# Masked keys of one attention block: built by GpSimd products from a stacked tile in SBUF, in four pieces per head block, in place of a copy through DRAM

### What is the reference?

```python
Q = split_heads(q @ W_q + b_q)              # 16 heads of 8
K = split_heads(k @ W_k + b_k)              # 120 keys for each sequence
V = split_heads(v @ W_v + b_v)
scores = jnp.einsum('bhqd,bhkd->bhqk', Q, K) / math.sqrt(D_K)
scores = jnp.where(mask == 0, jnp.float32(-1000000000.0), scores)
attn = jax.nn.softmax(scores, axis=-1)
out = jnp.einsum('bhqk,bhkd->bhqd', attn, V)
return out.reshape(B, S, D) @ W_o + b_o     # then the residual, and the router of the experts
```

### Which lines change?

`place_keys` and the DRAM tensor are gone. The block uses `stack_terms` and `masked_keys` as the other blocks do, but each head block's product is cut in four pieces, one for each sequence, and GpSimd's order for a group is: low part of the keys, product 0, 3 scatters, low part of the queries, product 1, 2 scatters, product 2, 2 scatters, product 3, 3 scatters. The reordering of weights and biases and the zeroing of KM[1] at the start are gone too. The first group's products are cut as well. Parts that only drop the semaphores and the helpers `dims_first`, `reorder` and `parts_free` are left out below.

```diff
+    PIECES = GB if route else 1
...
         def masked_keys(eng, v, g, par, units):
 
             at_least(eng, sc_ready, (g - 1) * S)
             for i in units:
                 eng.wait_ge(k3_in[i], 48 * (g + 1))
-                v.tensor_tensor(KM[par][:, i, :, :].rearrange("p b (j k) -> p b j k", k=KN),
-                                K3[:, i, :, :].unsqueeze(2).to_broadcast([TR, GB, 4, KN]),
-                                slots[:].unsqueeze(1).unsqueeze(3).to_broadcast([TR, GB, 4, KN]),
-                                ALU.mult).then_inc(km_ready[i], 1)
+                n = GB // PIECES
+                for b in range(0, GB, n):
+                    v.tensor_tensor(KM[par][:, i, b:b + n, :].rearrange("p b (j k) -> p b j k", k=KN),
+                                    K3[:, i, b:b + n, :].unsqueeze(2).to_broadcast([TR, n, 4, KN]),
+                                    slots[:].unsqueeze(1).unsqueeze(3).to_broadcast([TR, n, 4, KN]),
+                                    ALU.mult).then_inc(km_ready[i], 1)
...
-                sp.dma_start(PT[0][:, 0:D] if route else Wk[:], wk).then_inc(keys_first_in, 16)
+                sp.dma_start(Wk[:], wk).then_inc(keys_first_in, 16)
...
-                if route:
-                    dims_first(sp, 0, bq, weights_in)
...
                     for i in range(4):
-                        at_least(sp, km_ready[i], g)
+                        at_least(sp, km_ready[i], 4 * g if route else g)
...
-                def place_keys(g, par):
-
-                    sp.wait_ge(low_ready["k"], g + 1)
-                    for term, part in enumerate((HIGH, LOW, HIGH)):
-                        kept = R.keys.rearrange("(t q i f) -> t i q f", t=3, q=32, i=4)[term]
-                        sp.dma_start(kept, part["k"][:].bitcast(F32)).then_inc(keys_kept, 16)
-                    sp.wait_ge(keys_kept, 48 * g)
-                    if par == 1:
-                        sp.wait_ge(keys_empty, 1)
-                    at_least(sp, sc_ready, (g - 1) * S)
-                    of_head = R.keys.rearrange("(q j s k) -> j q s k", q=24, j=4, k=KN)
-                    for j in range(4):
-                        sp.dma_start(KM[par][j:TR:4, :, :, j * KN:(j + 1) * KN].bitcast(F32),
-                                     of_head[j]).then_inc(keys_in, 16)
...
-                        place_keys(g, g % 2)
-                        stack_queries(g, g % 2)
+                        stack_terms(g, g % 2)
...
                 def prepare(g, par):
                     low_part("k", g)
-                    if not route:
-                        masked_keys(pool, nc.gpsimd, g, par, (0,))
-                    scatter(g - 1, 4, 7)
+                    masked_keys(pool, nc.gpsimd, g, par, (0,))
+                    scatter(g - 1, 4, 3)
                     low_part("q", g)
-                    if not route:
-                        masked_keys(pool, nc.gpsimd, g, par, (1, 2, 3))
+                    masked_keys(pool, nc.gpsimd, g, par, (1,))
+                    scatter(g - 1, 11, 2)
+                    masked_keys(pool, nc.gpsimd, g, par, (2,))
+                    scatter(g - 1, 13, 2)
+                    masked_keys(pool, nc.gpsimd, g, par, (3,))
                     scatter(g - 1, 15, 3)
...
                 if route:
-                    nc.gpsimd.memset(KM[1][:].bitcast(F32), 0.0).then_inc(keys_empty, 1)
                     route.spares()
...
-                if route:
-                    reorder(Wk, 0)
...
                     if packed and j == 0:
-                        if not route or g == 0:
-                            pe.wait_ge(km_ready[i], g + 1)
-                        elif i == 0:
-                            pe.wait_ge(keys_in, 64 * g)
+                        pe.wait_ge(km_ready[i], PIECES * (g + 1))
                         pe.wait_ge(q3_in[i], 48 * (g + 1))
```

More of the change, by code:

```diff
@@ L677, in attention_phase @@
             q3_in = [sem(n_(f"q3_in{i}")) for i in range(4)]
-        if route:
-            keys_kept, keys_empty, keys_in = (sem(n_(s)) for s in ("keys_kept", "keys_empty", "keys_in"))
-            reordered = sem(n_("reordered"))
         sc_ready, mx_ready, sub_ready, exp_ready = (sem(n_(s)) for s in ("sc_ready", "mx_ready", "sub_ready", "exp_ready"))
@@ L683, in attention_phase @@
         rd_ready, ct_ready, o_done, x_added = (sem(n_(s)) for s in ("rd_ready", "ct_ready", "o_done", "x_added"))
-        n_first = 8 if route else 2 + (bk is not None)
+        n_first = 2 + (bk is not None)
         n_weights = 3 + sum(a is not None for a in (bq, bo, mask, causal, pad)) + (GB if bv is not None else 0)
-        n_weights += 3 * bool(route)
         n_weights += 2 * (ln is not None) + hepos
         n_prep = (bq is not None) + (pad is not None) + (5 if mask is not None else 0)
[L692 to L697, removed]
         def class_keys(pool, g, par):
@@ L708, in class_keys @@
                     ALU.mult).then_inc(km_ready[j], 1)
[L710 to L716, removed]
         def masked_keys(eng, v, g, par, units):
@@ L739, in ctx_load @@
                     sp.dma_start(CTX[par][:], I["ctxT"][:, bass.ds(g * GB, GB), :]).then_inc(ctx_in[par], 16)
-                sp.dma_start(PT[0][:, 0:D] if route else Wk[:], wk).then_inc(keys_first_in, 16)
-                if not route:
-                    if bk is not None:
-                        sp.dma_start(cols[:, 1:2], bk.rearrange("(p a) -> p a", a=1)).then_inc(keys_first_in, 16)
-                    sp.dma_start(slots[:], I["slots" if packed else "slot_classes"]).then_inc(keys_first_in, 16)
+                sp.dma_start(Wk[:], wk).then_inc(keys_first_in, 16)
+                if bk is not None:
+                    sp.dma_start(cols[:, 1:2], bk.rearrange("(p a) -> p a", a=1)).then_inc(keys_first_in, 16)
+                sp.dma_start(slots[:], I["slots" if packed else "slot_classes"]).then_inc(keys_first_in, 16)
                 if not own_keys:
                     ctx_load(0, 0)
-                for t, w in ((PT[0][:, D:2 * D] if route else Wq[:], wq), (Wv[:], wv), (Wo[:], wo)):
-                    sp.dma_start(t, w).then_inc(weights_in, 16)
-                if route:
-                    dims_first(sp, 0, bq, weights_in)
-                for c, v in ((0, None if route else bq),) + (((3, ln[0]), (4, ln[1])) if ln else ()):
+                for t, w in ((Wq, wq), (Wv, wv), (Wo, wo)):
+                    sp.dma_start(t[:], w).then_inc(weights_in, 16)
+                for c, v in ((0, bq),) + (((3, ln[0]), (4, ln[1])) if ln else ()):
                     if v is not None:
@@ L792, in stack_terms @@
                                          part["k"][32 * i:32 * i + 32, :].bitcast(F32)).then_inc(k3_in[i], 16)
[L793 to L798, removed]
-                def place_keys(g, par):
-                    sp.wait_ge(low_ready["k"], g + 1)
-                    for term, part in enumerate((HIGH, LOW, HIGH)):
-                        kept = R.keys.rearrange("(t q i f) -> t i q f", t=3, q=32, i=4)[term]
-                        sp.dma_start(kept, part["k"][:].bitcast(F32)).then_inc(keys_kept, 16)
-                    sp.wait_ge(keys_kept, 48 * g)
-                    if par == 1:
-                        sp.wait_ge(keys_empty, 1)
-                    at_least(sp, sc_ready, (g - 1) * S)
-                    of_head = R.keys.rearrange("(q j s k) -> j q s k", q=24, j=4, k=KN)
-                    for j in range(4):
-                        sp.dma_start(KM[par][j:TR:4, :, :, j * KN:(j + 1) * KN].bitcast(F32),
-                                     of_head[j]).then_inc(keys_in, 16)
-                def stack_queries(g, par):
                     sp.wait_ge(low_ready["q"], g + 1)
@@ L878, in low_part @@
                     src = QT[0][:] if step == "q" else KT[0][:].rearrange("p b k -> p (b k)")
-                    parts_free(pool, step, g)
+                    for i in range(4):
+                        at_least(pool, (k3_in if step == "k" else q3_in)[i], 48 * g)
                     pool.wait_ge(high_ready[step], g + 1)
@@ L1127, in high_part @@
                     act.wait_ge(ready[step], g + 1)
-                    parts_free(act, step, g)
+                    for i in range(4):
+                        at_least(act, (k3_in if step == "k" else q3_in)[i], 48 * g)
                     a.activation(HIGH[step][:], src, ACT.Copy).then_inc(high_ready[step], 1)
@@ L1203, in _ @@
                         at_least(act, prep, n_prep)
-                    if route and step == "ht":
-                        act.wait_ge(weights_in, 16 * n_weights)
-                        reorder(Wq, 1)
                     evict(step, 0, 0)
@@ L1363, in group @@
                             behind(g, s, par, False)
-                if route:
-                    pe.wait_ge(reordered, 1)
                 project(steps_of[0], 0, 0)
@@ L1373, in _ @@
                 for step in steps_of[1:]:
-                    if route and step == "q":
-                        pe.wait_ge(reordered, 2)
```

(1 more changed line is left out.)

### What does the profiler show before the change?

The page is one execution under the profiler, slowest core; times in us unless marked ns, Lnnn a source line. Parts: engine busy times, 40 slices in busy tenths (PEclk is TensorE's granted clock), DMA queues, the critical chain, the costliest instruction groups (busy, mean ns, idle before and its releaser), DMA issues. The chain is left out here.

```text
span 4035.9 us, 94365 instructions
## 1 busy us (share of the span) xinstructions
PE 3415.4 (85%) x31907; PEld 2476.8 (61%) x31907; DVE 3382.0 (84%) x6484; ACT 2374.1 (59%) x4442; POOL 1346.6 (33%) x876
## 2 busy tenths in 40 slices
PE   6983979999589699898388659999499998899999
PEld 3543646777467466666266537777366666677777
DVE  7888879999789798989655589998798897888888
ACT  2431647777267467776455437777576664566665
POOL 2210125555000102232434435554355552222222
PEclk9985979999599899999689869999699997899999
DMA  2001412222100133333211242221222222000000
GB/s 66 15 18 39 168 42 65 63 66 52 56 1 0 29 82 82 89 93 86 75 56 60 73 113 66 68 65 42 77 55 57 49 51 89 11 16 16 16 13 13
DMA packets 182176, 221.18 MB, mean 55 GB/s; under 512 B 59144, under 2 KB 131148, under 8 KB 178957
## 3 DMA queue, kind: packets, MB, share of 16 engines
q1 hardware_dynamic: 172277, 198.88, 18.0%
q0 software_dynamic: 8192, 16.92, 1.5%
q10 hardware_dynamic: 1432, 1.58, 0.2%
HBM read 64.15 MB, written 53.26 MB: 29 GB/s over the span
## 5 line engine op out<-in xcount | busy, mean ns | idle before, releaser
L1172 ACT ACTIVATE a_p<-a_p 128x480 f32<-128x480 f32 x832 | 501.5, 603 | 454.5 <-DVE a_p L996 447.0
L991 DVE TENSOR_REDUCE a_mx<-a_sc 128x4 f32<-128x480 f32 (+1 forms) x832 | 540.7, 650 | 80.0 <-PE a_sc L1282 56.5
L996 DVE TENSOR_TENSOR a_p<-a_sc,a_mx 128x480 f32<-128x480 f32 x832 | 531.8, 639 | 19.7 <-DVE a_mx L991 0.5
L1178 ACT ACTIVATE a_pt<-a_tp 120x512 f32<-120x512 f32 x832 | 484.9, 583 | 75.1 <-PE a_tp L1291 72.5
L1291 PE MATMUL a_tp<-ident,a_p 128*120 128x128 f32 x3328 | 507.5, 275 | 6.9 <-ACT a_pt L1178 6.9
L723 POOL TENSOR_TENSOR a_km<-a_k,a_slots 96x1920 fp32r<-96x1920 f32 x126 | 426.6, 3404 | 131.6 <-DMA a_k<-a_kh 131.6
L1291 PEld LDWEIGHTS a_tp<-ident,a_p 128*120 128x120 f32 x3328 | 405.4, 138 | 82.6 <-issue 33.9
L1276 PE MATMUL a_sc<-a_km,a_qr 96*128 96x480 f32 x768 | 395.9, 515 | 63.3 <-DVE a_p L996 47.3
L1315 PE MATMUL a_nd<-a_pt,a_vm 120*32 120x128 f32 x6656 | 297.5, 282 | 25.4 <-ACT a_pt L1178 25.0
L2276 ACT ACTIVATE f_s<-f_pu 128x512 f32<-128x512 f32 x256 | 153.3, 599 | 212.7 <-PE f_pv L1758 212.7
L1315 PE MATMUL a_nd<-a_pt,a_dm 120*32 120x128 f32 x6656 | 264.1, 273 | 0.0
(11 more groups left out here) (458 smaller groups left out, 8793.8 us busy)
## 6 DMA issues: line engine op xcount, KB each, us to landing
a_qr<-a_qh SPq DMA_DIRECT2D x372, 64.0 KB, 2.0
a_k<-a_kh SPq DMA_DIRECT2D x264, 60.0 KB, 2.0
a_ctx<-in_ctxT SPq DMA_DIRECT2D x64, 240.0 KB, 2.7
a_qr<-a_ql SPq DMA_DIRECT2D x186, 64.0 KB, 2.0
a_km<-stacked_keys SPq DMA_DIRECT2D x60, 180.0 KB
dispatched<-f_empty SPq DMA_DIRECT2D x8, 1040.0 KB, 20.0
f_xr<-dispatched SPq DMA_DIRECT2D x32, 260.0 KB, 2.6
chosen<-f_none SPq DMA_DIRECT2D x8, 1024.0 KB, 11.9
```

The lines of the kernel that those rows point to most:

```text
L991: v.tensor_reduce(mx[:], view, AX.X, ALU.max).then_inc(mx_ready, 1)
L996: v.tensor_tensor(PR[s % 4][:].rearrange("p (h k) -> p h k", k=k), view, mx[:].unsqueeze(2).to_broadcast([P, heads, k]), ALU.subtract).the ...
L1172: a.activation(PR[s % 4][:], PR[s % 4][:], ACT.Exp).then_inc(exp_ready, 1)
L1178: a.activation(PT[s % 4][0:KN, :], TP[s % 2][0:KN, :], ACT.Copy).then_inc(pt_ready, 1)
```

### What were the times without the change?

| what | value |
|---|---|
| time, median of 3 runs | 4040.15 us (4034.46 to 4044.07) |
| profiled execution: its own time | 4037.68 us |
| its span | 4035.9 us |
| TensorE busy, whole span | 3415.4 us (85%) |
| VectorE busy, whole span | 3382.0 us (84%) |
| ScalarE busy, whole span | 2374.1 us (59%) |
| GpSimd busy, whole span | 1346.6 us (33%) |
| block with the routing, 1600 to 1700 us: VectorE, TensorE, ScalarE, GpSimd busy | 91.55, 89.97, 69.38, 26.64 us |
| next attention block, 2500 to 2600 us: the same four | 91.64, 99.99, 73.42, 59.05 us |
| indirect transfers of the scatter, 1395 to 2000 us | median 0.968 us each on GpSimd, 2.3/3.5/7.8 us to landing (least, median, most) |

### Did it help?

Run time went up by 1.3%.

The changed kernel takes 4087.89 us (median of 6 runs, 4084.81 to 4091.53); the kernel before took 4034.41 us beside it. The ratio is 1.0128, 95% interval 1.0115 to 1.0142: slower by about 52 us by the ratio (53.5 us between the medians), outside the forecast range.

A forecast was written before the change was run, and what follows sets the result against it. The prediction took VectorE's softmax chain to set the block's pace; its terms, -4 - 3 at the start, +3 for late keys and +2 for held VectorE operations, summed to -2 us, so 4038 us, range 4016 to 4064 us.

The forecast's parts named there:

- What bounds the block: Routing block: VectorE's softmax chain sets the pace (69.2 us of scores waits); removing the copy through DRAM gains nothing once running.
- The start, 7 us sooner: Block's start: 4 us off for GpSimd's zeroing holding VectorE, 3 us more for the reordering and eight small bias transfers.
- GpSimd's added work: Each group of the block: 16 pieces of 0.99 us add 15.8 us on GpSimd, which fits on average.
- Late keys, 3 us: Product 3, wanted at the next group's step 3: 0 to 1 us late in seven or eight groups, some 3 us.
- about 2 us for small VectorE operations that meet a product: Running block: small VectorE operations that meet a product on GpSimd add about 2 us in all.
- The strongest way to slower, 4070 us: Products, scatters, landing waits late every group, scores held 2 us in 15 groups; VectorE's routing operations wait: about 4070 us.

### Why was the prediction wrong?

**The main cause.** While GpSimd runs a product that reads SBUF, a VectorE operation whose two operands both lie in SBUF stands still until the product ends, and so do some tensor_scalars from SBUF to SBUF. The change puts 223 us more of work on GpSimd (142.6 to 365.1 us) into the block with the routing, the only attention block with many small VectorE operations from SBUF to SBUF between its softmax steps, and VectorE sets the pace there. It became busy for 538.5 us of the block in place of 494.9 us, with the same work, and the block's scores took 593.4 us in place of 540.7 us. With products that nothing reads or waits for, put into the old kernel at the same places, the time rose by 1.26% (the change: 1.28%), though without the gain that the change has at the start; with products cut to one column, the rest of the keys left out, the changed kernel took 0.9986 of the time before.

**What bounds the block: right.** The prediction said that VectorE's chain sets the pace and that the copy through DRAM is on no path. The scores' waits end with VectorE's subtraction before and after (69.2 and 134.4 us), and the copy's removal gained nothing in the running block: even with products of one column the block took 537.7 us in place of 540.7 us, a smaller gain than that of its start.

**The start, 7 us sooner: right.** Without the zeroing, the reordering and the eight small transfers the first softmax operation starts 7.6 us earlier.

**GpSimd's added work: right in size.** A piece of 96x480 elements takes 0.99 us, as forecast from the first block's product of 128x480.

**Late keys, 3 us: not seen.** The last product of a group was expected 0 to 1 us late in every second group. In such a group it was ready 0.2 us after TensorE had gone idle (1771.25 us), and the scores that need it waited for VectorE until 1772.3 us. After the first group no wait of the scores names a product. What the term would have cost without the longer waits for VectorE is not shown.

**The step that failed: "about 2 us for small VectorE operations that meet a product".** The mechanism had been seen in the zeroing, a tensor_scalar of 128x8 elements standing still for 4.45 us, but its term stood in the sum without a count of the operations that meet a product or of what each pays, and it was mis-sized by more than twenty times. VectorE's busy time grew by 43.6 us although that 4.45 us was gone, so the holds that the products add in the running block are about 48 us, an estimate from these two numbers, and its idle time ahead of the softmax's maximum grew by 9 us more (26.0 to 35.0 us in waits for the scores). Two things were left out:

- The kind of operation. A zeroing reads nothing, and in these runs it held only operations like the tensor_scalar. A product reads SBUF and also holds a tensor_tensor or scalar_tensor_tensor with both operands in SBUF, and most of the routing's arithmetic is that: 128x128 products went from 0.28 and 0.29 to 1.12 and 0.96 us, one of 128x16 from 0.18 to 0.91 us. In the old kernel with products that nobody reads, a 128x64 product of VectorE beside them took 2.00 us in five groups; with memsets in their place it took 0.23 us beside a memset, in five groups too. The Trainium skill, "SBUF — State Buffer", section "Who interferes with whom", says that a VectorE instruction with two SBUF inputs contends with a GpSimd instruction that reads SBUF and not with one that only writes it; the runs with products and with memsets agree.
- Where they meet. The routing's longest chain falls in the steps in which twelve products run in a row (11.52 us), so one held operation follows another, most of them to the end of a piece.

**The strongest way to slower, 4070 us, named this mechanism as its second half**, VectorE's routing operations waiting as they did for the zeroing, but beside keys that are late in every group, which did not happen, and its time was still 18 us short.

The next attention block gives no warning of this: there GpSimd is busy 59% of the time, with whole products, and VectorE is as busy as in the block with the routing (91.6 of 100 us in both, before). The likely reason, argued and not tested, is that it has no routing and its softmax operations read the scores from PSUM.

### What carries over to other kernels?

Before work moves to an idle GpSimd, list the VectorE operations that run beside it and mark those with two SBUF operands (held here beside products) and the tensor_scalars from SBUF to SBUF (held beside products and memsets): each that meets such an instruction can stand still for the rest of it, at times for the rest of the row, and if VectorE sets the pace, the kernel pays that time. GpSimd's low busy share says nothing of that. Short pieces limit a single hold (0.67 against 3.07 us for the same operation), but a chain of such operations pays for piece after piece, and the two kernels' times did not part clearly (ratios 1.0128 in pieces, 1.0149 whole, intervals that overlap). What would be left is to put the products where VectorE works from PSUM, which was not tried, or to leave the work with the DMA queues.

### What did the runs show of the hardware that was not expected?

A hold can last over many GpSimd instructions. A VectorE product issued inside a row of products that follow each other every 0.96 us was let in at the end of the one that had just begun (1.12 us in all). Another, issued inside a row of four, was held over the last two (2.00 us). The first of them, issued in another kernel while the instruction ahead of the row was running, stood still for 11.8 us, over all twelve, and under a row of memsets a tensor_scalar of 128x8 elements stood still for 10.7 us. In the changed kernel operations were issued at that point too (a tensor_scalar during the low part of the queries, 0.60 us) and were let in before the row. The Trainium skill, "SBUF — State Buffer", section "SBUF: two separate sides", has the loser blocked for the whole instruction of the other; these rows show holds of up to twelve instructions, and the measurement decides. What decides between the two outcomes was not found; the place of issue alone does not.

TensorE's granted clock was lower too. Busy for 486.0 of 543 us of the block, it had been granted 0.98 on average; busy for 511.0 of 595 us, it was granted 0.94. With one-column products it was 0.98 again. What this alone costs was not measured; it may be part of the 9 us that VectorE waits longer for the scores.
